# A vision block on one NeuronCore: one of six products of the first feed-forward pass handed to ScalarE and GpSimd

## The chip, the cores and the metric

The kernel runs on one core of a Trainium2 chip. The metric is the device time of one execution in microseconds (us). The engines are PE (TensorE, matmuls), DVE (VectorE), ACT (ScalarE), POOL (GpSimd) and SP (SyncE, which here only issues DMAs). Each runs its own instruction stream in order; between engines the kernel waits on semaphores.

## What is computed

The reference, cut to what matters here. The first function gives 32 images of 256 rows; with a class token in front each image has 257 tokens of 256 channels. Attention follows, and then the feed-forward part with quantised activations and weights:

```python
def _act_fake_quant(x, clip_factor):
    scale = jax.nn.sigmoid(clip_factor) * jnp.max(jnp.abs(x)) / QMAX
    return jnp.clip(_ste_round(x / scale), -QMAX - 1.0, QMAX) * scale

h = _L0_tok_ref(x, L0_tok_scharr)                        # edges of the grey image
h = jnp.concatenate([broadcast(cls_tok), h], axis=1)
h = h + _L0_attn_ref(_layernorm(h), ...)
# feed-forward on _layernorm(h); H = 256 channels, I = 704 inner channels
xq   = _act_fake_quant(x, clip_x[0])
gate = jnp.einsum('bsh,ih->bsi', xq, _weight_fake_quant(w_gate))
up   = jnp.einsum('bsh,ih->bsi', xq, _weight_fake_quant(w_up))
h    = _act_fake_quant(jax.nn.silu(gate) * up, clip_down[0])
out  = jnp.einsum('bsi,hi->bsh', h, _weight_fake_quant(w_down))
```

The second quantisation needs the largest magnitude of `silu(gate) * up` over all tokens. So no token can be finished before all of them have been through the first two matrices, and the feed-forward part is made of two passes.

## The kernel before

The attention part comes first and is not touched. It leaves the normalised-to-be tokens in SBUF (`h2`).

The first feed-forward pass handles the 8192 image tokens as 16 blocks of 512 (`NB`, `TB`). A block has four token tiles of 128 (`TT`) and, on the inner side, six tiles of 128 channels (`IT`), the last of them only 64 wide. Each engine has a function that is called for n = 0 to 17 (`pipe`), with the work of different blocks in one step:

- block n: the four token tiles are normalised and quantised to int8 (`xi`), tiles 0 and 1 by ACT (`normalise`, L1428), tiles 2 and 3 by POOL (L1395). POOL then converts all four to bf16 (`xb`, L1399), after it has waited for ACT.
- block n-1: PE transposes them into the PSUM tile `XP` (`turn_x`, L1675), after its own matmuls for k=3 of block n-2. ACT copies them to SBUF (`place_x`, L1436), after the silu of k=4.
- block n-2: for k = 0 to 5 PE computes gate and up of inner tile k (`gate_up`, L1658: two matmuls of 512 tokens for each) into `GU[k % 3]`, a pair of PSUM banks; there are three pairs. ACT applies silu to the gate half (L1450), into one of four slots of `silu`. DVE multiplies the slot by the up half in PSUM (L1558), into the block's tile `h` in SBUF. DVE then takes the largest magnitude of that tile (`largest`, L1547). The maximum of k is issued behind the product of k+1, so that it never waits for the product just in front of it.

PE may fill `GU[k % 3]` only when the product of k-3 has been made (`prod_done`): this is the ring that couples PE, ACT and DVE. ACT may refill a slot of `silu` when the product four before is made. When a block's six products are there, SP saves the first eight blocks to DRAM, and the tiles `hb` of block b are reused by block b+2.

After the last maximum, DVE and PE form the scale of the second quantisation, and the second pass (`pipe2`) scales, converts, multiplies by the third matrix and writes the result. It is not touched, except that a buffer of it, `hq[0]`, is idle during the first pass.

Of the kernel before, what the change touches and what calls it, by code (L numbers as in the profile page):

```python
# [35 lines left out]
IT = (I + P - 1) // P  # L36
# [37 lines left out]
def vit_tower(nc, x, cls_tok, scharr, w_qkv, b_qkv, w_out, b_out, clip_x, clip_down,  # L74
# [8 lines left out]
    with ctx:  # L83
# [1179 lines left out]
        gu_done, silu_done = sem("gu_done"), sem("silu_done")  # L1263
        prod_done = sem("prod_done")
        pmax_done = sem("pmax_done")
# [19 lines left out]
        def on(b):  # L1285
            return not isinstance(b, int) or 0 <= b < NB

        def pipe(eng, step):
# [49 lines left out]
        def _(sp):  # L1338
            def save(n, par):
                b = n - 2  # L1340
                if on(b) and b < NR - 2:
                    waitb(sp, prod_done, b, IT, IT)
                    for d, ps, ks in parts(b):
                        sp.dma_start(d, hb[par][ps, ks, :]).then_inc(h_saved[par], 16)
# [4 lines left out]
            sp.wait_ge(gu_done, NB * IT)  # L1349
            sp.wait_ge(prod_done, NB * IT)  # L1350

# [28 lines left out]
        @block.gpsimd  # L1380
        def _(pool):
            for i, w in enumerate(hb + hkept):
                if i:
                    pool.wait_ge(s_pad, i)
                nc.gpsimd.memset(w[IW[-1]:P, IT - 1, :], 0.0).then_inc(s_pad, 1)
            pool.wait_ge(s_pad, NPAD)
            def quantise(n, par):

                if on(n):
                    waitb(pool, xq_t, n - 2, 1, 1)  # L1390
                    if n == 0:
                        pool.wait_ge(c_step, C_COEF)
                    for t in range(2, TT):
                        i = tile_of(n, t, 1)
                        nc.gpsimd.tensor_scalar(xi[par][:, t, :], h2f[:, tile_of(n, t, D)], rstd2[:, i], nbias[:, i],  # L1395
                                                ALU.mult, ALU.add).then_inc(xquant, 1)
                    waitb(pool, xquant, n, 3, 2)
                    waitb(pool, xnorm_act, n, 2, 2)
                    nc.gpsimd.tensor_scalar(xb[par][:, :, :], xi[par][:, :, :], 1.0, 0.0,  # L1399
                                            ALU.mult, ALU.add).then_inc(xquant, 1)  # L1400

            pipe(pool, quantise)

        @block.scalar
        def _(act):
# [15 lines left out]
            def normalise(b, par, t):  # L1421

                if on(b):
                    if b == 0:
                        act.wait_ge(c_step, C_COEF)
                    waitb(act, xquant, b - 2, 3, 3)
                    i = tile_of(b, t, 1)
# [10 lines left out]
            def first(n, par):  # L1438
# [5 lines left out]
                if on(bG):  # L1444
                    for k in range(IT):
                        waitb(act, gu_done, bG, IT, k + 1)
                        j = IT * bG + k
                        if j >= NSI:
                            act.wait_ge(prod_done, j - NSI + 1)
                        nc.scalar.activation(silu[0:IW[k], j % NSI, :], GU[k % 3][0:IW[k], 0, :], ACT.Silu,  # L1450
                                             scale=gsc[0:IW[k], k:k + 1]).then_inc(silu_done, 1)
                        if k in (0, 2):
                            normalise(n, par, k // 2)
                        if k == 4:
                            place_x(bT, 1 - par)
                else:
                    for t in range(2):
                        normalise(n, par, t)
                    place_x(bT, 1 - par)
# [28 lines left out]
        def _(dve):  # L1488
# [49 lines left out]
            def first(n, par):  # L1538
                b = n - 2
                if on(b):  # L1540
                    h = h_of(b, par)
                    def largest(k):

                        waitb(dve, prod_done, b, IT, k + 1)
                        if b == 0 and k == IT - 1:
                            dve.wait_ge(s_pad, NPAD)
                        last = nc.vector.tensor_reduce(pmax[:, b:b + 1, k:k + 1], h[:, k:k + 1, :], AX.X, ALU.max,  # L1547
                                                       apply_absolute_value=True)
                        if k == IT - 1:
                            last.then_inc(pmax_done, 1)  # L1550

                    if b == 0:
                        class_products()
                    if 2 <= b < NR:
                        dve.wait_ge(h_saved[par], 32 * (b // 2))
                    for k in range(IT):
                        waitb(dve, silu_done, b, IT, k + 1)
                        nc.vector.tensor_tensor(h[0:IW[k], k, :], silu[0:IW[k], (IT * b + k) % NSI, :],  # L1558
                                                GU[k % 3][0:IW[k], 1, :], ALU.mult).then_inc(prod_done, 1)
                        if k >= 1:  # L1560
                            largest(k - 1)
                    largest(IT - 1)
                    if b == 0:
# [3 lines left out]

            dve.wait_ge(pmax_done, NB)
            go(nc.vector.tensor_reduce(hsc[:, :], pmax[:, :, :].rearrange("p b k -> p k b"), AX.X, ALU.max))
# [59 lines left out]
        def _(pe):  # L1629
# [38 lines left out]
            def turn_x(b, par):  # L1668

                if on(b):  # L1670
                    waitb(pe, xquant, b, 3, 3)
                    waitb(pe, xqT_ready, b - 1, 1, 1)
# [6 lines left out]
            def first(n, par):  # L1679
# [60 lines left out]
```

## Time and profile before

| | |
|---|---|
| three timed runs | 1146.64, 1149.0, 1153.44 us (median 1149.0) |
| the profiled execution | 1149.57 us, of which the span shows 1147.9 |
| PE busy | 988.3 us (86%) |
| DVE busy | 818.0 us (71%) |
| ACT busy | 686.0 us (60%) |
| POOL busy | 535.2 us (47%) |

The shares are means over three very different stages: attention up to about 928 us, the first feed-forward pass up to 1055, the second up to the end. What the change is worth is read from the middle one. "Busy" counts the time in which at least one instruction of the engine is under way; consecutive instructions of an engine overlap a little, so a duration is slightly longer than the distance between two starts.

### The profile page before, as it was taken

How to read it: one execution, taken by the hardware profiler on the slowest of the kernel's cores; microseconds unless marked ns; L12 is line 12 of the kernel's file. 1: busy time of each engine (PE TensorE's matmuls, PEld its weight loads, DVE VectorE, ACT ScalarE, POOL GpSimd, SP SyncE). 2: the span in 40 equal slices, each digit the busy share in tenths (PEclk: the TensorE clock that was granted, in tenths of full speed). 3: DMA queues.
4: the chain of work that ended last, by engine and by line, in shares of the span. 5: the costliest groups of instructions: out<-in, count | busy, mean ns of one | idle time of the engine just before them, and what ended most of it. 6: DMA issues, size and time to landing. Idle time of an engine off the chain costs nothing. (4 is left out here: it accounts for less than half of the span.)

```text
span 1147.9 us, 28206 instructions
## 1 busy us (share of the span) xinstructions
PE 988.3 (86%) x9731; PEld 707.8 (62%) x9742; DVE 818.0 (71%) x1969; ACT 686.0 (60%) x1171; POOL 535.2 (47%) x685
## 2 busy tenths in 40 slices
PE   6768988899999999999999999999888978887776
PEld 5446766666666776766667767667666743333454
DVE  3465566667777777777777776777665569998787
ACT  1345655556666666666666666666553347885776
POOL 6345555555656566556565665566443242220000
PEclk8788999989999999999999999999998999998878
DMA  7665555545556555555555555544432005501873
GB/s 193 148 150 137 142 140 133 136 122 139 130 139 153 144 140 146 149 142 129 137 147 149 144 144 149 144 129 106 104 86 62 13 2 202 202 1 51 275 251 121
DMA packets 154480, 152.92 MB, mean 133 GB/s; under 512 B 26639, under 2 KB 150836, under 8 KB 152372
## 3 DMA queue, kind: packets, MB, share of 16 engines
q1 hardware_dynamic: 152328, 151.87, 49.0%
q8 instruction: 35, 0.57, 0.2%
q10 hardware_dynamic: 2092, 0.27, 0.2%
q14 instruction: 25, 0.20, 0.1%
HBM read 67.49 MB, written 28.35 MB: 83 GB/s over the span
## 5 line engine op out<-in xcount | busy, mean ns | idle before, releaser
L577 ACT ACTIVATE prob<-ST 128x772 f32<-128x772 f32 x256 | 209.3, 818 | 150.8 <-PE ST L1022 144.1
L788 DVE TENSOR_REDUCE mneg<-SX 128x2 f32<-128x258 f32 x256 | 108.0, 422 | 150.8 <-PE SX L1008 150.4
L1005 PE MATMUL SX<-kst,qst 96*128 96x257 bf16 (+1 forms) x1024 | 161.1, 251 | 24.8 <-DMA qst<-qpart 15.0
L790 DVE TENSOR_REDUCE mneg<-SX 128x2 f32<-128x514 f32 x256 | 174.3, 681 | 0.0
L1022 PE MATMUL ST<-qst,kst 98*128 98x256 bf16 (+2 forms) x1536 | 138.9, 223 | 12.1 <-DMA qst<-mpart 11.8
L1008 PE MATMUL SX<-mask_s,ident_b 128*128 128x256 bf16 x512 | 143.0, 279 | 0.0
L462 POOL TENSOR_SCALAR_AFFINE_SELECT prob<-prob 128x1016 f32<-128x1016 f32 x128 | 142.2, 1111 | 0.0
L1022 PEld LDWEIGHTS ST<-qst,kst 98*128 98x128 bf16 x1536 | 121.3, 99 | 29.6 <-DMA qst<-mpart 11.0
L1005 PEld LDWEIGHTS SX<-kst,qst 96*128 96x128 bf16 x1024 | 92.1, 99 | 73.1 <-issue 37.7
L1041 PE MATMUL G<-prob,vaug 128*32 128x256 f32 (+2 forms) x3072 | 117.2, 282 | 20.3 <-POOL prob L462 19.4
L1041 PEld LDWEIGHTS G<-prob,vaug 128*32 128x32 f32 x3072 | 83.2, 111 | 54.3 <-POOL prob L462 26.3
L510 POOL TENSOR_TENSOR gray<-xin 128x512 f32<-128x512 f32 x32 | 40.7, 1272 | 118.2 <-ACT xin L657 118.2
L487 POOL TENSOR_TENSOR kpart<-kqr,kpart 128x512 bf16<-128x512 f32 x32 | 37.0, 1156 | 101.3 <-ACT kpart L629 101.3
L1450 ACT ACTIVATE work<-GU,gsc 128x512 f32<-128x512 f32 x96 | 65.4, 685 | 23.7 <-PE GU L1658 23.4
L460 POOL TENSOR_TENSOR tick<-half 128x2 f32<-128x2 f32 x128 | 29.8, 233 | 100.9 <-ACT prob L577 100.8
L1060 PE MATMUL M<-gst,cw 102*32 102x256 f32 x1024 | 74.1, 406 | 0.8 <-ACT habs L607 0.8
L1711 PE MATMUL GU<-wdT,hq 128*128 128x256 bf16 x384 | 55.2, 313 | 22.5 <-ACT hq L1478 22.5
L1073 PE MATMUL M<-xT,wqkv 128*128 128x256 f32 x256 | 74.0, 412 | 0.0
L1084 PE MATMUL M<-xT,wqkv 128*128 128x256 f32 x256 | 73.0, 407 | 0.1
L1658 PE MATMUL GU<-work,wgT 128*128 128x512 bf16 (+1 forms) x185 | 56.3, 383 | 18.9 <-ACT work L1436 8.8
L598 ACT ACTIVATE qpart<-M,bq 128x256 bf16<-128x256 f32 x64 | 30.3, 473 | 60.2 <-PE M L1084 60.2
L482 POOL TENSOR_TENSOR kqr<-kqr,kpart 128x512 f32<-128x512 f32 x32 | 37.2, 1162 | 61.0 <-ACT kqr L589 61.0
(232 smaller groups left out, 2079.1 us busy)
## 6 DMA issues: line engine op xcount, KB each, us to landing
kst<-kpart SPq DMA_DIRECT2D x192, 128.5 KB, 2.5
xin<-in_x SPq DMA_DIRECT2D x32, 768.0 KB, 5.7
gst<-gray_dram SPq DMA_DIRECT2D x96, 256.0 KB
qst<-qpart SPq DMA_DIRECT2D x192, 128.0 KB, 2.4
h_dram<-hb SPq DMA_DIRECT2D x8, 1280.0 KB, 4.6
gray_dram<-gray SPq DMA_DIRECT2D x32, 256.0 KB, 3.3
result<-oy SPq DMA_DIRECT2D x32, 256.0 KB, 3.1
hb<-h_dram SPq DMA_DIRECT2D x5, 1280.0 KB, 6.4
```

The source lines that it names most:

```text
L462: nc.gpsimd.affine_select(p, p, [[0, 4], [-1, 2], [1, P - 1]], ALU.is_ge, 0.0, base=1, channel_multiplier=-1).then_inc(sel_done, 1)
L577: nc.scalar.activation(prob[:, g % 2, 2 * (u % 2):2 * (u % 2) + 2, 0:QEND], ST[:, :, 0:QEND], ACT.Exp).then_inc(exp_done, 1)
L788: nc.vector.tensor_reduce(mneg[:, 0, u // 4, 0, at], SX[:, :, S0:S0 + P + 1], AX.X, ALU.max, negate=True)
L790: nc.vector.tensor_reduce(mneg[:, 1, u // 4, 0, at], SX[:, :, S1:S1 + T], AX.X, ALU.max, negate=True).then_inc(max_done, 1)
L1005: mm(SX[:, r, at:at + k], qst[par][0:SR, 2 * u + r, P * t:P * t + P], kst[par][0:SR, 2 * u + r, 0:k], start=t == 1, stop=False)
L1008: last = mm(o, ident_b[:, :], mask_s[:, :, :], start=False, stop=True)
L1022: last = mm(ST[0:KEYS[k], r, QAT[k]:QAT[k] + QN[k]], kst[par_][:, i, KFIRST[k]:KFIRST[k] + KEYS[k]], qst[par_][:, i, Q0[k]:IMG], start=Tru ...
L1041: last = mm(o, vaug[par_][0:KEYS[k], k, head_at(4 * g + j), :], prob[0:KEYS[k], g % 2, j, QAT[k]:QAT[k] + QN[k]], start=k == 0, stop=k == ...
L1060: last = mm(M[1][32 * j:32 * j + 32, IMG * f:IMG * f + IMG], cw[:, f, :], gst[:, 4 * t + j, :], start=True, stop=True)
L1073: last = mm(M[m][:, 0:IMG], wqkv[:, c, D + P * m:D + P * m + P], xT[:, c, 1:T], start=c == 0, stop=c == KC - 1)
L1084: last = mm(M[0][:, 0:IMG], wqkv[:, c, P * m:P * m + P], xT[:, c, 1:T], start=c == 0, stop=c == KC - 1)
L1450: nc.scalar.activation(silu[0:IW[k], j % NSI, :], GU[k % 3][0:IW[k], 0, :], ACT.Silu, scale=gsc[0:IW[k], k:k + 1]).then_inc(silu_done, 1)
```

## The change

Call the product of inner tile k in a block "product k".

- Product 1 (`KP`) leaves DVE. ACT copies the up half of `GU[1]` from PSUM to SBUF right behind the silu of k=1 (`up`, laid over the idle `hq[0]`, two buffers by block parity). POOL multiplies it with the silu. The PSUM pair of k=1 is free for k=4 when the copy is done (`up_copied`); the slot of `silu` is free when POOL's product is made (`prod_pool`).
- Of the four token tiles, ACT normalises one (before two) and POOL three (before two). POOL's product stands between its normalises and its conversion.
- DVE takes the maxima over two inner tiles at a time: 0 and 1 behind product 3, 2 and 3 behind product 4, 4 and 5 behind product 5.
- Whoever waited for product 1 through `prod_done` now waits through `prod_pool`: DVE's maximum, ACT's silu of k=5, SP's save.

```diff
+        KP = 1
+        BY_DVE = tuple(k for k in range(IT) if k != KP)
+        up = hq[0][:, 0:4, :].rearrange("p k t -> p (k t)").bitcast(fp32).rearrange("p (i t) -> p i t", i=2)
...
+        def wait_product(eng, b, k):
+            if 0 <= b < NB:
+                if k == KP:
+                    eng.wait_ge(prod_pool, b + 1)
+                else:
+                    eng.wait_ge(prod_done, len(BY_DVE) * b + BY_DVE.index(k) + 1)
...
             def quantise(n, par):
+                b = n - 2
                 if on(n):
                     waitb(pool, xq_t, n - 2, 1, 1)
-                    for t in range(2, TT):
+                    for t in range(1, TT):
                         i = tile_of(n, t, 1)
                         nc.gpsimd.tensor_scalar(xi[par][:, t, :], h2f[:, tile_of(n, t, D)], rstd2[:, i], nbias[:, i],
                                                 ALU.mult, ALU.add).then_inc(xquant, 1)
+                if on(b):
+                    if 2 <= b < NR:
+                        pool.wait_ge(h_saved[par], 32 * (b // 2))
+                    waitb(pool, up_copied, b, 1, 1)
+                    waitb(pool, silu_done, b, IT, KP + 1)
+                    waitb(pool, pmax_done, b - 2, IT // 2, 1)
+                    nc.gpsimd.tensor_tensor(h_of(b, par)[:, KP, :], silu[:, (IT * b + KP) % NSI, :],
+                                            up[:, par, :], ALU.mult).then_inc(prod_pool, 1)
+                if on(n):
+                    waitb(pool, xquant, n, 4, 3)
+                    waitb(pool, xnorm_act, n, 1, 1)
                     nc.gpsimd.tensor_scalar(xb[par][:, :, :], xi[par][:, :, :], 1.0, 0.0,
...
                         nc.scalar.activation(silu[0:IW[k], j % NSI, :], GU[k % 3][0:IW[k], 0, :], ACT.Silu,
                                              scale=gsc[0:IW[k], k:k + 1]).then_inc(silu_done, 1)
-                        if k in (0, 2):
-                            normalise(n, par, k // 2)
+                        if k == 0:
+                            normalise(n, par, 0)
+                        if k == KP:
+                            waitb(act, prod_pool, bG - 2, 1, 1)
+                            nc.scalar.copy(up[:, par, :], GU[k % 3][:, 1, :]).then_inc(up_copied, 1)
...
                     def largest(k):
-                        waitb(dve, prod_done, b, IT, k + 1)
+                        for i in (k, k + 1):
+                            wait_product(dve, b, i)
...
+                        nc.vector.tensor_reduce(pmax[:, b, k:k + 2], h[:, k:k + 2, :], AX.X, ALU.max,
+                                                apply_absolute_value=True).then_inc(pmax_done, 1)
...
-                    for k in range(IT):
+                    for k in BY_DVE:
                         waitb(dve, silu_done, b, IT, k + 1)
                         nc.vector.tensor_tensor(h[0:IW[k], k, :], silu[0:IW[k], (IT * b + k) % NSI, :],
                                                 GU[k % 3][0:IW[k], 1, :], ALU.mult).then_inc(prod_done, 1)
-                        if k >= 1:
-                            largest(k - 1)
-                    largest(IT - 1)
+                        if k in (3, 4):
+                            largest(2 * (k - 3))
+                    largest(IT - 2)
...
-                        if k >= 3:
-                            waitb(pe, prod_done, bG, IT, k - 2)
+                        if k == KP + 3:
+                            waitb(pe, up_copied, bG, 1, 1)
                         else:
-                            waitb(pe, prod_done, bG - 1, IT, IT - 2 + k)
+                            wait_product(pe, bG if k >= 3 else bG - 1, (k - 3) % IT)
```

The order of DVE's instructions for one block before. `hb1` is the block's tile of products, `GU0` to `GU2` are the three PSUM pairs, and the rows are products 0 to 5 (L1558) and the maxima (L1547):

```order
L1558 TENSOR_TENSOR hb1<-work,GU0 128x512 [waits silu_done,h_saved1]
L1558 TENSOR_TENSOR hb1<-work,GU1 128x512 [waits silu_done]
L1547 TENSOR_REDUCE pmax<-hb1 128x1 [waits prod_done]
L1558 TENSOR_TENSOR hb1<-work,GU2 128x512 [waits silu_done]
L1547 TENSOR_REDUCE pmax<-hb1 128x1 [waits prod_done]
L1558 TENSOR_TENSOR hb1<-work,GU0 128x512 [waits silu_done]
L1547 TENSOR_REDUCE pmax<-hb1 128x1 [waits prod_done]
L1558 TENSOR_TENSOR hb1<-work,GU1 128x512 [waits silu_done]
L1547 TENSOR_REDUCE pmax<-hb1 128x1 [waits prod_done]
L1558 TENSOR_TENSOR hb1<-work,GU2 64x512 [waits silu_done]
L1547 TENSOR_REDUCE pmax<-hb1 128x1 [waits prod_done] x2
```

The same block in the changed kernel (products L1586, maxima L1577):

```order
L1586 TENSOR_TENSOR hb1<-work,GU0 128x512 [waits silu_done,h_saved1]
L1586 TENSOR_TENSOR hb1<-work,GU2 128x512 [waits silu_done]
L1586 TENSOR_TENSOR hb1<-work,GU0 128x512 [waits silu_done]
L1577 TENSOR_REDUCE pmax<-hb1 128x2 [waits prod_pool,prod_done]
L1586 TENSOR_TENSOR hb1<-work,GU1 128x512 [waits silu_done]
L1577 TENSOR_REDUCE pmax<-hb1 128x2 [waits prod_done]
L1586 TENSOR_TENSOR hb1<-work,GU2 64x512 [waits silu_done]
L1577 TENSOR_REDUCE pmax<-hb1 128x2 [waits prod_done]
```

Between the two products that use `GU0` (0 and 3) stood product 1, maximum 0, product 2 and maximum 1; now product 2 alone stands there. All three maxima come behind product 3.

ACT's order for one block in the changed kernel, from the silu of k=0 to that of k=5 (silus L1477, normalise L1455, the new copy L1483, `place_x` L1463):

```order
L1477 ACTIVATE work<-GU0,gsc 128x512 [waits prod_done,gu_done]
L1455 ACTIVATE oy1<-h2,mean2,rstd2 128x256 [waits xquant]
L1477 ACTIVATE work<-GU1,gsc 128x512 [waits prod_done,gu_done]
L1483 COPY hq0<-GU1 128x512 [waits prod_pool]
L1477 ACTIVATE work<-GU2,gsc 128x512 [waits prod_done,gu_done]
L1477 ACTIVATE work<-GU0,gsc 128x512 [waits prod_done,gu_done]
L1477 ACTIVATE work<-GU1,gsc 128x512 [waits prod_done,gu_done]
L1463 COPY work<-XP 128x1024 [waits gu_done,xq_t]
L1477 ACTIVATE work<-GU2,gsc 64x512 [waits prod_pool,gu_done]
```

Before, there was no copy behind the second silu, and a second normalise stood between the silus of k=2 and k=3. PE's order is the same as before, and only one of its waits differs: k=4 waits for the copy.

## Rows read from the trace of the kernel before

**Rows 1.** Busy time by stretch: each engine's busy us and instructions, PE clock, DMA share, GB/s.
```profile
975.00:1000.00 25.00, 21.40 (x115) 9.32 (x116) 25.00 (x43) 20.39 (x33) 6.64 (x10) 1.00 0.54 213
```

**Rows 2.** Waits in 938 to 1056 us: total us, times, longest.
```profile
PE GU L1658 <- ACT work L1436: 8.4, 12, 0.7
PE GU L1658 <- DVE hb L1558: 5.8, 11, 1.2
DVE hb L1558 <- ACT work L1450: 0.5, 2, 0.3
```

**Rows 3.** DVE's maxima and products by line: duration in ns, min/median/max.
```profile
L1547 DVE TENSOR_REDUCE pmax<-hb x60: 662/668/680, 941.6 to 1011.7; 128x1 f32<-128x512 f32 x60
...
L1558 DVE TENSOR_TENSOR hb<-work,GU x60: 664/667/689, 940.0 to 1010.5; 128x512 f32<-128x512 f32 x50, 64x512 f32<-64x512 f32 x10
```

**Rows 4.** DVE in order of time: start us, duration; first products of blocks 0, 1, 15; the end.
```profile
939.97 0.69 DVE L1558 TENSOR_TENSOR hb<-work,GU 128x512 f32<-128x512 f32 x1 [0.16 <-ACT work L1450]
...
947.95 1.28 DVE L1558 TENSOR_TENSOR hb<-work,GU 128x512 f32<-128x512 f32 x2
...
1047.96 1.26 DVE L1558 TENSOR_TENSOR hkept<-work,GU 128x512 f32<-128x512 f32 x2
...
1055.21 0.34 DVE L1569 TENSOR_REDUCE hsc<-pmax 128x6 f32<-128x102 f32 x1
```

**Rows 5.** One step of the first pass in order of time, all engines.
```profile
997.96 1.26 DVE L1558 TENSOR_TENSOR hb<-work,GU 128x512 f32<-128x512 f32 x2
998.37 0.69 ACT L1450 ACTIVATE work<-GU,gsc 128x512 f32<-128x512 f32 x1
998.68 0.60 PE L1658 MATMUL GU<-work,wgT 128*128 128x512 bf16 x2 [0.35 <-DVE hb L1558]
998.96 0.59 ACT L1428 ACTIVATE oy<-h,mean,rstd 128x256 int8<-128x256 f32 x1
...
999.70 1.04 POOL L1399 TENSOR_SCALAR oy<-oy 128x1024 bf16<-128x1024 int8 x1 [5.03 <-ACT oy L1428]
999.76 0.69 ACT L1450 ACTIVATE work<-GU,gsc 128x512 f32<-128x512 f32 x1 [0.21 <-PE GU L1658]
...
1000.34 0.67 DVE L1547 TENSOR_REDUCE pmax<-hb 128x1 f32<-128x512 f32 x1
...
1001.65 1.00 ACT L1436 COPY work<-XP 128x1024 bf16<-128x1024 bf16 x1
...
1002.71 0.60 PE L1658 MATMUL GU<-work,wgT 128*128 128x512 bf16 x2 [0.70 <-ACT work L1436]
```

**Rows 6.** Block 0, in order of time: a silu and the product that waits for it.
```profile
940.24 1.39 ACT L1450 ACTIVATE work<-GU,gsc 128x512 f32<-128x512 f32 x2
...
940.96 0.69 DVE L1558 TENSOR_TENSOR hb<-work,GU 128x512 f32<-128x512 f32 x1 [0.31 <-ACT work L1450]
```

**Rows 7.** DVE: a wide maximum by line (ns), and three instructions of the second pass.
```profile
L689 DVE TENSOR_REDUCE wd_sc<-xin x1: 1612/1612/1612, 910.2 to 910.2; 128x2 f32<-128x1408 f32 x1
...
1079.42 0.69 DVE L1603 TENSOR_TENSOR oy<-GU,sd_row 128x512 f32<-128x512 f32 x1 [1.27 <-PE GU L1711]
1080.15 1.22 DVE L1609 TENSOR_TENSOR oy<-oy,h 128x1024 f32<-128x1024 f32 x1
1081.29 1.66 DVE L1593 TENSOR_SCALAR hkept<-hkept,hsc 128x512 int8<-128x512 f32 x4
```

**Rows 8.** Instructions by line (ns): ACT's copies from PSUM, POOL's two-input operation, POOL's normalises.
```profile
L615 ACT COPY yun<-G x64: 566/584/585, 110.2 to 910.5; 128x512 f32<-128x512 f32 x64
...
L487 POOL TENSOR_TENSOR kpart<-kqr,kpart x32: 1153/1156/1160, 57.6 to 862.1; 128x512 bf16<-128x512 f32 x32
...
L1395 POOL TENSOR_SCALAR oy<-h,rstd,mean x32: 553/555/584, 932.9 to 1029.8; 128x256 int8<-128x256 f32 x32
```

**Rows 9.** The saves among the DMA issues: count, KB, us to landing.
```profile
h_dram<-hb SPq DMA_DIRECT2D x8, 1280.0 KB, 4.6
```

**Rows 10.** Before block 0, in order of time.
```profile
934.07 1.04 POOL L1399 TENSOR_SCALAR oy<-oy 128x1024 bf16<-128x1024 int8 x1
...
935.17 0.62 PE L1675 MATMUL XP<-ident_b,oy 128*128 128x128 bf16 x8 [0.69 <-POOL oy L1399]
```

More of the change, by code:

```diff
@@ L1263, in vit_tower @@
         gu_done, silu_done = sem("gu_done"), sem("silu_done")
-        prod_done = sem("prod_done")
+        prod_done, prod_pool, up_copied = sem("prod_done"), sem("prod_pool"), sem("up_copied")
+        KP = 1
+        BY_DVE = tuple(k for k in range(IT) if k != KP)
+        up = hq[0][:, 0:4, :].rearrange("p k t -> p (k t)").bitcast(fp32).rearrange("p (i t) -> p i t", i=2)
         pmax_done = sem("pmax_done")
@@ L1286, in on, with wait_products @@
             return not isinstance(b, int) or 0 <= b < NB
+        def wait_product(eng, b, k):
[4 more added lines that the diff above has]
+                    eng.wait_ge(prod_done, len(BY_DVE) * b + BY_DVE.index(k) + 1)
+        def wait_products(eng, b):
+            if 0 <= b < NB:
+                eng.wait_ge(prod_pool, b + 1)
+                eng.wait_ge(prod_done, len(BY_DVE) * (b + 1))
         def pipe(eng, step):
@@ L1341, in save @@
                 if on(b) and b < NR - 2:
-                    waitb(sp, prod_done, b, IT, IT)
+                    wait_products(sp, b)
                     for d, ps, ks in parts(b):
@@ L1349, in _ @@
             sp.wait_ge(gu_done, NB * IT)
-            sp.wait_ge(prod_done, NB * IT)
+            wait_products(sp, NB - 1)
             def fetch(i):
@@ L1396, in quantise @@
                                                 ALU.mult, ALU.add).then_inc(xquant, 1)
-                    waitb(pool, xquant, n, 3, 2)
-                    waitb(pool, xnorm_act, n, 2, 2)
+                if on(b):
[9 more added lines that the diff above has]
+                    waitb(pool, xnorm_act, n, 1, 1)
                     nc.gpsimd.tensor_scalar(xb[par][:, :, :], xi[par][:, :, :], 1.0, 0.0,
@@ L1425, in normalise @@
                         act.wait_ge(c_step, C_COEF)
-                    waitb(act, xquant, b - 2, 3, 3)
+                    waitb(act, xquant, b - 2, 4, 4)
                     i = tile_of(b, t, 1)
@@ L1448, in first @@
                         if j >= NSI:
-                            act.wait_ge(prod_done, j - NSI + 1)
+                            wait_product(act, (j - NSI) // IT, (j - NSI) % IT)
                         nc.scalar.activation(silu[0:IW[k], j % NSI, :], GU[k % 3][0:IW[k], 0, :], ACT.Silu,
                                              scale=gsc[0:IW[k], k:k + 1]).then_inc(silu_done, 1)
-                        if k in (0, 2):
-                            normalise(n, par, k // 2)
+                        if k == 0:
[3 more added lines that the diff above has]
+                            nc.scalar.copy(up[:, par, :], GU[k % 3][:, 1, :]).then_inc(up_copied, 1)
                         if k == 4:
@@ L1456, in first @@
                 else:
-                    for t in range(2):
-                        normalise(n, par, t)
+                    normalise(n, par, 0)
                     place_x(bT, 1 - par)
@@ L1542, in largest @@
                     def largest(k):
-                        waitb(dve, prod_done, b, IT, k + 1)
-                        if b == 0 and k == IT - 1:
+                        for i in (k, k + 1):
+                            wait_product(dve, b, i)
+                        if b == 0 and k == IT - 2:
                             dve.wait_ge(s_pad, NPAD)
[L1547 to L1550, printed above, removed]
+                        nc.vector.tensor_reduce(pmax[:, b, k:k + 2], h[:, k:k + 2, :], AX.X, ALU.max,
+                                                apply_absolute_value=True).then_inc(pmax_done, 1)
                     if b == 0:
@@ L1566, in _ @@
             pipe(dve, first)
-            dve.wait_ge(pmax_done, NB)
+            dve.wait_ge(pmax_done, NB * IT // 2)
             go(nc.vector.tensor_reduce(hsc[:, :], pmax[:, :, :].rearrange("p b k -> p k b"), AX.X, ALU.max))
@@ L1670, in turn_x @@
                 if on(b):
-                    waitb(pe, xquant, b, 3, 3)
+                    waitb(pe, xquant, b, 4, 4)
                     waitb(pe, xqT_ready, b - 1, 1, 1)
```

## The prediction

> **What bounds the kernel now.** I first split the span by stage. Up to about 928 us the attention part runs, which the change leaves alone; the first feed-forward pass runs from its first product at 939.97 to its last maximum at 1055.21, and the second pass follows. In the first pass the view of busy time by stretch shows VectorE busy 25.00 of 25.00 us, PE 21.4, ScalarE 20.4, GpSimd 6.6 [rows 1]. The waits say the same: VectorE waited twice for a silu, 0.5 us in all, while PE waited for VectorE's products and for ScalarE's copy [rows 2]. So VectorE sets the pace: 16 steps (one block of 512 tokens each) of 12 instructions, six products and six maxima, each lasting 0.67 us [rows 3]. They overlap a little. From the first product of block 1 (947.95) to that of block 15 (1047.96) are 14 steps in 100.01 us [rows 4]: 7.144 us a step, 0.595 us an instruction start to start.
>
> The change takes work from that engine, so the next question is what else closes a loop through a step. PE may compute product k only when product k-3 has left the PSUM pair that both use. I read one step in order of time [rows 5], calling its six products p0 to p5. p0 starts at 997.96, and PE's group k=3, which overwrites p0's pair, at 998.68: 0.72 later. Its silu starts at 999.76, 1.08 later, after four matmuls. From the start of a silu to the product that waited for it are 0.72 us (940.24 to 940.96, [rows 6]). So p3 can never start sooner than 0.72 + 1.08 + 0.72 = **2.52 us after p0**. Today nobody sees that: between p0 and p3 VectorE has p0, p1, max 0, p2, max 1, which is 5 x 0.595 = 2.98 us.
>
> **The change part by part.**
> *VectorE's work.* It loses one product a step (-0.60) and does three maxima over two tiles for six over one. One tile of 512 takes 0.67 [rows 3]; 1408 elements in two rows take 1.612 [rows 7]. That is (1.612 - 0.667) / 896 = 1.05 ns an element, so 1024 last about 1.21 us. Start to start, another instruction over 1024 elements gives 1.14 (1080.15 to 1081.29, [rows 7]); I take 1.14 for a two-tile maximum, with 1.13 and 1.21 as bounds. The last maximum of a step now stands directly behind p5 and waits for p5's own end. In the rows of before, a maximum that follows a product waits for the product before that one, and costs nothing. A product-like instruction whose successor waits for it shows 0.73 start to start (1079.42 to 1080.15), of which it lasts 0.69 [rows 7]; for p5, which lasts 0.67, that is 0.71 in place of 0.60. Bounds: 0.60 and 0.73. The sum of VectorE's work is 4 x 0.60 + 0.71 + 3 x 1.14 = 6.53 us a step, 0.61 less than now.
>
> On that wait the Trainium skill, VectorE: DVE Perf Modes, section The DRAIN you can't avoid, says that the pipe is emptied after every instruction and that a semaphore after each costs nothing extra. By it p5 would cost 0.60 and the result below would be 1.8 us less; the rows (0.60 against 0.73) disagree, and I go by them.
>
> *VectorE's order.* It is now p0, p2, p3, max 0+1, p4, max 2+3, p5, max 4+5: p0 and p3 are 2 x 0.60 = 1.20 us apart in work. The loop through PE and ScalarE still needs 2.52, since its three edges are untouched. So VectorE must stand still for 1.32 us in each step, which is more than the 0.61 that it saved. The rest of the step lies behind p3 in one row on VectorE: 0.60 + 1.14 + 0.60 + 1.14 + 0.71 + 1.14 = 5.33. Step: 2.52 + 5.33 = **7.85 us against 7.14, +0.71**.
>
> *Does another wait come later than this one?* PE's k=0 of the next block waits for the copy of transposed tokens, at 1002.71, 4.75 after p0; plus 1.08 and 0.72 its p0 could start at 6.55 [rows 5], before 7.85. p2 needs the silu of k=2. In the new schedule, counted from the old p0: silu 0 starts at 4.75 + 1.08 = 5.83 and holds ScalarE for 0.59 (998.37 to 998.96, [rows 5]), the normalise for 0.49 (a duration of 0.59 less the 0.10 by which ScalarE's instructions overlap), silu 1 for 0.59, the new copy for 0.59. Silu 2 starts at 8.09, so p2 starts at 8.81, 0.96 after the new p0. That is later than its turn (0.60) but within the 2.52, so it costs nothing more; if that cover were gone it would be 0.36 a step.
>
> *ScalarE.* It loses one normalise (0.49) and gains a copy of 128x512 out of PSUM, 0.58 by the nearest row [rows 8]. In sum six silus, one normalise, two copies: 6 x 0.59 + 0.49 + 0.59 + 0.90 (1.00 at 1001.65, less the overlap, [rows 5]) = 5.5 of 7.85 us. The cost of the copy is 0, hidden as above. Behind it on ScalarE stand the silus of k=2 and k=3; the latter is wanted at p0 + 1.80, when ScalarE has been free for nearly 1 us.
>
> *GpSimd.* It gains a third normalise (0.56) and a product. The nearest row for that is a product-like instruction of two inputs at 128x512, 1.156 [rows 8]; I take 1.16. Its work is 3 x 0.56 + 1.16 + 1.04 = 3.9 of 7.85 us. The product starts when the copy has landed. The copy starts at 7.50 and ends at 8.08; GpSimd follows ScalarE by 0.15 (999.55 to 999.70, [rows 5]); so it runs from 8.23 to 9.39, 1.54 after p0. Max 0+1 waits for it, at p0 + 3.12: 1.5 us to spare, so even at twice the price it costs 0. Behind the product stands the conversion of the next block, ended at p0 + 2.6 and wanted by PE a step later. SyncE's saves wait for GpSimd's product too, but p5 comes later anyway, and a save lands in 4.6 us [rows 9], inside a step.
>
> *Start and end.* Before block 0 the conversion (934.07) waits for GpSimd's normalises, the transposes (935.17) for the conversion, and all that follows up to p0 (939.97) for these [rows 4, 10]. A third normalise puts 0.53 in front of it. Behind the last maximum nothing changes.
>
> *Sum.* 16 steps x 0.71 = 11.3 us (the first step has its own waits, and I give it the same), plus 0.5 is 11.8. The profiled execution took 1149.57 (span 1147.9), 0.6 above the median of 1149.0. So 1161.4 for it, and **1161 us** on the median's scale, 1.0% slower. Within this case the bounds are: 7.71 a step (maxima at 1.13, no wait at p5), giving 1159; and 8.1 (maxima at 1.21), giving 1165.
>
> **The rivals.**
> A: *VectorE stays the bound and the gain arrives.* The step is then 6.55, by VectorE's sum and by the second loop alike: -0.59 x 16 + 0.5, or 1140 us. It speaks for it that VectorE is busy for the whole stretch; it decides if p3's silu can be there 1.2 us after p0. Against it is the 2.52 in the rows, of which no edge is shortened. Maxima of two tiles at twice the rate would lead to the same 1140, since the second loop then binds; 1408 elements in 1.61 us speak against that. Chance 0.08.
> B: *the gains and losses cancel.* If some 0.4 of the 1.32 were recovered, because the first loop's edges overlap in a way the rows hide, a step would be 7.45 and the time 1154. Chance 0.07.
> C: *GpSimd's product and VectorE hinder each other.* If each product held VectorE for its full 1.16 us, up to 18.6 us would come on top, 1180. But it runs between p0 + 0.4 and p0 + 1.5, where VectorE mostly waits, and today VectorE's maximum beside the conversion (1000.34) lasts the same 0.67 as elsewhere [rows 3, 5]. The Trainium skill, GPSIMD Engine Reference, section Specifications, says that the two share SBUF interfaces and contend when VectorE has two SBUF inputs or a two-port mode; VectorE's products here read one operand from PSUM, so by it C would cost nothing. Chance 0.03.
> D: *PE's clock falls* because PE's busy share sinks from 21.40 / 25 = 86% to 86% x 7.14 / 7.85 = 78%. At half the clock the 1.08 from PE's start to the silu would at most double: 16 x 1.08 = 17 more, 1178. The granted clock was 1.00 in the stretch in spite of a gap of 0.70 in front of PE in each step [rows 1, 5]. Chance 0.02.
>
> **How the numbers follow.** My forecast has 0.80. What can be told from no change is about 0.5%, or 5.7 us. Slower holds my forecast, C and D: 0.85. B lies at +0.45%, so it is the share of no change, 0.07. Faster is A, 0.08. The forecast's own range with the scatter of the runs (3 us either way) is 1157 to 1166. The range asked for reaches to B on one side and a little beyond the upper bound on the other: 1154 to 1167.
>
> **What would show it.** In the changed profile VectorE's busy time in the stretch falls to about 83%, with an idle time of 1.3 us a step: 0.4 before p2 and 0.9 before p3, each ended by ScalarE's silu. The first product of one block stands 7.85 after that of the block before. The two-tile maximum lasts 1.20 to 1.21, and max 4+5 starts 0.71 after p5. GpSimd's product lasts 1.16 and nobody waits for it. I would be wrong if p3 starts within 1.3 us of p0, or if max 0+1 turns out to wait for GpSimd.

## The result, and the profile after

| | before | changed |
|---|---|---|
| median of 4 runs each | 1148.34 us | 1162.15 us |
| range | 1146.64 to 1153.44 | 1160.65 to 1164.36 |
| profiled execution (span) | 1149.57 (1147.9) | 1162.61 (1160.9) |

The ratio is 1.0116, with a 95% interval of 1.0081 to 1.015: the changed kernel is about 13 us slower. 1161 was forecast, within 1154 to 1167.

The changed kernel's page: span, then busy time of each engine over the whole span.

```profile
span 1160.9 us, 28253 instructions
...
PE 991.9 (85%) x9731; PEld 707.5 (61%) x9742; DVE 810.3 (70%) x1905; ACT 685.5 (59%) x1171; POOL 562.9 (48%) x717
```

DVE's busy time fell by 7.7 us, and the kernel still became slower. The busy time in the same stretch as [rows 1], PE, PE's weight loads, DVE, ACT, POOL, then PE's clock:

```profile
975.00:1000.00 25.00, 19.83 (x101) 8.04 (x102) 21.01 (x26) 17.68 (x29) 12.99 (x18) 1.00 0.48 186
```

DVE was never idle there before; now it works 21.0 of 25 us. POOL's work has doubled. PE's clock is 1.00 as before. The waits of the changed kernel from 938 to 1070 us say for what DVE waits:

```profile
POOL hb L1421 <- ACT hq L1483: 38.4, 10, 4.3
ACT work L1477 <- PE GU L1686: 35.9, 52, 1.5
...
DVE hb L1586 <- ACT work L1477: 12.1, 12, 1.9
...
DVE hkept L1586 <- ACT work L1477: 6.7, 6, 1.2
```

DVE waited 0.5 us for silus before [rows 2]; now it waits 18.8 us. Nobody waits for POOL's product. One step of the changed kernel, engine by engine in order of time (start us, duration): DVE, then ACT, PE and POOL.

```profile
994.44 0.67 DVE L1586 TENSOR_TENSOR hb<-work,GU 64x512 f32<-64x512 f32 x1
995.21 1.22 DVE L1577 TENSOR_REDUCE pmax<-hb 128x2 f32<-128x1024 f32 x1
996.35 1.48 DVE L1586 TENSOR_TENSOR hb<-work,GU 128x512 f32<-128x512 f32 x2
998.88 0.69 DVE L1586 TENSOR_TENSOR hb<-work,GU 128x512 f32<-128x512 f32 x1 [1.05 <-ACT work L1477]
...
998.16 0.69 ACT L1477 ACTIVATE work<-GU,gsc 128x512 f32<-128x512 f32 x1 [1.05 <-PE GU L1686]
...
997.08 0.60 PE L1686 MATMUL GU<-work,wgT 128*128 128x512 bf16 x2 [0.88 <-DVE hb L1586]
...
996.66 1.27 POOL L1421 TENSOR_TENSOR hb<-work,hq 128x512 f32<-128x512 f32 x1 [4.00 <-ACT hq L1483]
```

Product 0 (p0) starts at 996.35. PE's group k=3 follows at 997.08, its silu at 998.16, p3 at 998.88. PE waits for DVE, ACT for PE, DVE for ACT: the ring shows itself in the three brackets. In the step before, p3 started at 990.98, 7.90 us earlier.

### The profile page after: what moved, and what is told of

It reads as the page before. It is cut to its first block and busy times, and to the rows that moved or that the text cites. A ratio compares the mean times of both kernels' runs of the same rounds, so it can differ in the third digit from the quotient of the medians.

```text
span 1160.9 us, 28253 instructions
## 1 busy us (share of the span) xinstructions
PE 991.9 (85%) x9731; PEld 707.5 (61%) x9742; DVE 810.3 (70%) x1905; ACT 685.5 (59%) x1171; POOL 562.9 (48%) x717
## 5 line engine op out<-in xcount | busy, mean ns | idle before, releaser
L510 POOL TENSOR_TENSOR gray<-xin 128x512 f32<-128x512 f32 x32 | 40.8, 1274 | 118.9 <-ACT xin L657 118.8
L1477 ACT ACTIVATE work<-GU,gsc 128x512 f32<-128x512 f32 x96 | 66.0, 688 | 35.9 <-PE GU L1686 35.9
L482 POOL TENSOR_TENSOR kqr<-kqr,kpart 128x512 f32<-128x512 f32 x32 | 37.0, 1156 | 63.0 <-ACT kqr L589 63.0
L1095 PE MATMUL M<-wqkv,xT 128*128 128x256 f32 x256 | 65.8, 402 | 0.0
```

## Where the 13 us lie

From here on I compare the first pass by itself, since single executions differ by several us elsewhere. "Stage" is the time from the first product of block 0 to the instruction behind the last maximum (before: 939.97 to 1055.21, [rows 4]). "Step" is the distance of p0 to the next block's p0. For the changed kernel the rows of DVE in order of time are:

```profile
939.70 0.69 DVE L1586 TENSOR_TENSOR hb<-work,GU 128x512 f32<-128x512 f32 x1 [0.17 <-ACT work L1477]
...
948.96 1.28 DVE L1586 TENSOR_TENSOR hb<-work,GU 128x512 f32<-128x512 f32 x2
...
1059.86 1.30 DVE L1586 TENSOR_TENSOR hkept<-work,GU 128x512 f32<-128x512 f32 x2
...
1067.88 0.33 DVE L1597 TENSOR_REDUCE hsc<-pmax 128x6 f32<-128x102 f32 x1
```

| part of the span | before | changed | difference |
|---|---|---|---|
| attention, up to POOL's first memset of the pass | 928.19 | 926.81 | -1.38 |
| from there to p0 of block 0 | 11.78 | 12.89 | +1.11 |
| block 0 | 7.98 | 9.26 | +1.28 |
| blocks 1 to 14 | 100.01 | 110.90 | +10.89 |
| block 15 up to the last maximum | 7.25 | 8.02 | +0.77 |
| behind the last maximum | 92.69 | 93.02 | +0.33 |
| span | 1147.9 | 1160.9 | +13.0 |

So nearly all of it is in the steps, and the stage takes 128.2 us where it took 115.2.

## The experiments

My theory: the step is set by the loop through one PSUM pair, p0, PE's k=3, its silu, p3 (2.53 us), plus everything that stands behind p3 on DVE. The rivals: the hand-over to ACT and POOL costs something of its own, or DVE and POOL hinder each other.

| kernel | stage us | step us | ratio to before (95%) |
|---|---|---|---|
| before | 115.2 | 7.14 | |
| changed | 128.2 and 127.4 | 7.90 | 1.0116 (1.0081 to 1.015) |
| pool_product_twice | 129.9 | 7.90 | 1.0095 (1.0058 to 1.0132) |
| pairs_only | 126.0 | 7.83 | 1.0096 (1.0058 to 1.0133) |
| max23_behind_p5 | 130.8 | 8.17 | 1.0116 (1.0055 to 1.0177) |
| max45_behind_p2 | 124.7 | 7.70 | 1.0069 (1.0036 to 1.0102) |
| pairs_only_max45_behind_p0 | 114.1 | 7.05 and 7.04 | 1.0004 (0.9976 to 1.0032) |
| max45_behind_p0 | 111.9 | 6.84 | 0.9957 (0.9928 to 0.9986) |
| max45_norm_late | 111.1 | 6.84 | 0.9966 (0.9941 to 0.9992) |
| max45_norm_late_warm | 111.0 | 6.84 | 0.9971 (0.9951 to 0.9991) |
| max_2_1_3 | 108.5 | 6.63 | 0.9922 (0.9888 to 0.9956) |

The column gives the step that recurs: inside an execution it repeats within about 0.02 us, apart from the first blocks (0, in some kernels also 1 and 2) and one or two in the middle (8 and 9). The whole time scatters by several us from run to run, so the step is the sharper measure.

### Is it the order on DVE? The last maximum behind the next product 0

```diff
                     for k in BY_DVE:
                         ...
-                        if k in (3, 4):
-                            largest(2 * (k - 3))
-                    largest(IT - 2)
+                        if k == 0 and b > 0:
+                            largest(IT - 2, b - 1)
+                        if k in (3, 4):
+                            largest(2 * (k - 3))
+                    if b == NB - 1:
+                        largest(IT - 2)
```

> The changed kernel with one edit: the two-tile maximum 4+5 of a block is issued behind the next block's product 0 instead of in front of it. VectorE's order per step is then p0, max 4+5 of the block before, p2, p3, max 0+1, p4, max 2+3, p5. Theory (the ring through one PSUM pair makes p3 start no sooner than 2.53 us after p0, and what stands behind p3 adds up in a row): the 1.13 us of that maximum now fill the idle time. A step is 2.53 + 0.60 + 1.13 + 0.59 + 1.13 + 0.60 = 6.58 us by that loop; ScalarE's row (PE's k=0 at p0 + 4.77, silu 0 1.07 later, silu 2 2.11 after it, p2 0.75 after that, then p3, max, p4, max, p5, p0) takes 13.35 us for two steps, 6.68. So 6.7 us a step against 7.92 in the changed kernel and 7.14 before: about 1144 us, some 4 us below the kernel before. Rival 1 (the hand-over to ScalarE and GpSimd itself costs the 0.7 us a step): the place of a maximum changes little, 1160. Rival 2 (two-tile maxima are dear in themselves): the same, 1160.

Measured: median 1143.91 us, ratio 0.9957, step 6.84 (6.7 expected). One instruction moved by one place gives back the whole 13 us and some more. Both rivals fall as main causes: hand-over, copy and two-tile maxima are all still there. The step is 0.14 longer than I had worked out, and the rows show why. DVE in order of time, then PE and ACT in the same step:

```profile
1020.85 1.27 DVE L1587 TENSOR_TENSOR hkept<-work,GU 64x512 f32<-64x512 f32 x2
1022.04 1.20 DVE L1578 TENSOR_REDUCE pmax<-hkept 128x2 f32<-128x1024 f32 x1
1023.55 1.37 DVE L1587 TENSOR_TENSOR hkept<-work,GU 128x512 f32<-128x512 f32 x2 [0.31 <-ACT work L1477]
...
1027.69 1.27 DVE L1587 TENSOR_TENSOR hkept<-work,GU 64x512 f32<-64x512 f32 x2
...
1021.57 0.60 PE L1690 MATMUL GU<-work,wgT 128*128 128x512 bf16 x2
...
1022.45 0.59 PE L1690 MATMUL GU<-work,wgT 128*128 128x512 bf16 x2
...
1022.81 1.39 ACT L1477 ACTIVATE work<-GU,gsc 128x512 f32<-128x512 f32 x2
```

p5 (1020.85) frees the pair for k=2 (1021.57). PE takes its groups in order, so k=3 comes 0.88 behind it (1022.45), although p0 has long freed its own pair. Silu 3 follows 1.07 later, p3 0.72 after that, at 1024.24 (the second of the two at 1023.55). From p3 to the next p5 (1027.69) DVE works without a gap for 3.45. The loop is 0.72 + 0.88 + 1.07 + 0.72 + 3.45 = 6.84.

### The same maximum one place later

The edit is the same, with `if k == 2` in place of `if k == 0`.

> The same as the run before it, but the maximum 4+5 of the block before stands behind the next block's product 2 instead of product 0. Theory: it still fills the idle time in front of p3, but p2 waits for ScalarE's silu of k=2 (p2 at 8.70 us after the last p0), and the 1.13 us then come behind that wait: 8.70 + 0.60 + 1.13 + 0.60 + 1.13 + 0.59 + 1.13 + 0.60 = 14.48 us for two steps, 7.24 a step, about 1152 us. If only the loop p0 to p3 counted and not ScalarE's row, this would be as fast as the run before it (1143 to 1144).

Measured: step 7.70, ratio 1.0069. It is worse than behind p0, as expected, but by 0.86 and not by 0.5. What I had worked out through ACT's row was not what bound. DVE's rows of one step:

```profile
1002.52 1.27 DVE L1587 TENSOR_TENSOR hb<-work,GU 64x512 f32<-64x512 f32 x2
1005.04 0.69 DVE L1587 TENSOR_TENSOR hb<-work,GU 128x512 f32<-128x512 f32 x1 [1.25 <-ACT work L1477]
1005.65 1.21 DVE L1578 TENSOR_REDUCE pmax<-hb 128x2 f32<-128x1024 f32 x1
1006.78 0.68 DVE L1587 TENSOR_TENSOR hb<-work,GU 128x512 f32<-128x512 f32 x1
```

p5 starts at 1002.52 and the next p2 at 1005.04, 2.52 later: the same loop, by another pair (k=2 uses the pair of k=5). From p2 to the next p5 DVE has p2, max 4+5, p3, max 0+1, p4 and max 2+3: 0.61 + 1.13 + 0.60 + 1.13 + 0.59 + 1.13 = 5.19, and 2.52 + 5.19 = 7.71. So the ring can bind at another pair too, not only at that of p0 and p3.

### Did giving away product 1 matter?

In this kernel everything is as before but for the maxima:

```diff
-                        if k >= 1:
-                            largest(k - 1)
-                    largest(IT - 1)
+                        if k in (3, 4):
+                            largest(2 * (k - 3))
+                    largest(IT - 2)
```

> The kernel before with one part of the change alone: maxima over two tiles, at the places where the changed kernel has them (0+1 behind product 3, 2+3 behind product 4, 4+5 behind product 5). All six products stay on VectorE; no copy, no product on GpSimd, normalises two and two. Theory: the loop p0 to p3 (2.53 us) leaves room for product 1, so giving it away gained nothing; a step is again 2.53 + 0.60 + 1.13 + 0.59 + 1.13 + 0.77 + 1.13 = 7.9 us, the stage from first product to last maximum some 127.5 us (115.2 before, 128.2 in the changed kernel), the time about 1161. Rival (the hand-over to ScalarE and GpSimd costs something of its own): clearly below 7.9 a step.

Measured: step 7.83 with all six products on DVE, against 7.90 with five. Stage 126.0, ratio 1.0096. DVE's rows of one step:

```profile
1001.14 1.87 DVE L1559 TENSOR_TENSOR hb<-work,GU 128x512 f32<-128x512 f32 x3
1003.67 0.69 DVE L1559 TENSOR_TENSOR hb<-work,GU 128x512 f32<-128x512 f32 x1 [0.66 <-ACT work L1450]
...
1007.13 0.67 DVE L1559 TENSOR_TENSOR hb<-work,GU 64x512 f32<-64x512 f32 x1
1007.83 1.22 DVE L1548 TENSOR_REDUCE pmax<-hb 128x2 f32<-128x1024 f32 x1
1008.97 1.87 DVE L1559 TENSOR_TENSOR hb<-work,GU 128x512 f32<-128x512 f32 x3
```

Three products now stand between 1001.14 and the wait, and p3 is again 2.53 after p0. The wait is shorter by just the product that was kept. Nearly the whole loss of the change is thus in the place of the maxima. The 0.07 less than in the changed kernel lies at p5: the maximum behind it starts 0.70 later here (1007.13 to 1007.83), 0.77 later there (994.44 to 995.21).

> As the run before it (all products on VectorE), with the maximum 4+5 of a block behind the next block's product 0. Theory: p0 and p3 are then 3 x 0.60 + 1.13 = 2.93 us of VectorE's work apart, more than 2.53, as are p5 and the next p2; nothing waits and the step is VectorE's sum, 6 x 0.595 + 3 x 1.13 = 6.97 us against 7.14 before. Stage about 112.7 us, time about 2.5 us below the kernel before. It tells how much of the gain of the reordered kernel (6.84 a step) is from the hand-over: 0.13 us a step.

The edit puts the last of these maxima behind the next p0. Measured: ratio 1.0004, step 7.05 in blocks 1 to 8 and 7.04 in blocks 10 to 13. DVE's sum (6.97 expected) is reached in blocks 9 and 14 alone. In the early blocks p0 also waits for the save of two blocks earlier, long done, and stands 0.68 behind p5 (1.36 for the two, the second lasting 0.69):

```profile
991.81 1.36 DVE L1559 TENSOR_TENSOR hb<-work,GU 64x512 f32<-64x512 f32 x2
```

Later on there is no such wait and p0 stands 0.59 behind p5, but the step is hardly shorter, 7.04. DVE and ACT in such a block:

```profile
1034.10 1.27 DVE L1559 TENSOR_TENSOR hkept<-work,GU 64x512 f32<-64x512 f32 x2
...
1036.42 1.95 DVE L1559 TENSOR_TENSOR hkept<-work,GU 128x512 f32<-128x512 f32 x3
...
1035.90 0.69 ACT L1450 ACTIVATE work<-GU,gsc 128x512 f32<-128x512 f32 x1 [0.25 <-PE GU L1662]
1036.48 0.59 ACT L1428 ACTIVATE oy<-h,mean,rstd 128x256 int8<-128x256 f32 x1
1036.97 0.68 ACT L1450 ACTIVATE work<-GU,gsc 128x512 f32<-128x512 f32 x1
```

p5 (1034.10) frees the pair for k=2 (PE at 1034.82), silu 2 follows at 1035.90, the second normalise of this kernel at 1036.48, silu 3 at 1036.97, and p3 at 1037.68: 3.58 us after p5. From there to the next p5 (1041.14) DVE works for 3.46; together 7.04. In the early blocks p3 comes 3.60 behind p5, by this row and by DVE's own with the wait for the save alike. So DVE's sum doesn't bind here; a loop with the second normalise in it does. In block 14, where no normalise is left to do, the step is 6.97.

Next to `max45_behind_p0` (6.84) this kernel shows what the hand-over is worth in a good order: 0.2 us a step. The normalise that went to POOL has a part in that; how much is not shown by itself.

### Removing the wait at p5

Product 5 is moved in front of the maximum 2+3, so that the last maximum no longer stands right behind the product it needs.

```diff
-                        if k in (3, 4):
-                            largest(2 * (k - 3))
-                    largest(IT - 2)
+                        if k == 3:
+                            largest(0)
+                    largest(2)
+                    largest(IT - 2)
```

> The changed kernel with product 5 moved in front of the maximum 2+3 (order p0, p2, p3, max 0+1, p4, p5, max 2+3, max 4+5). It takes away the wait of the maximum 4+5 for the product just in front of it (0.77 us start to start in place of 0.60). If that were all: 7.73 us a step, 3 us less, 1159. Theory: p5 needs the silu of k=5, which starts 4.60 us after p0 and lets p5 start at 5.32, while VectorE would be there at 4.85; both maxima then follow: 5.32 + 0.60 + 1.13 + 1.13 = 8.18 us a step, 4.5 us more, about 1166.

Measured: step 8.17 (8.18 expected). The stage is 130.8, 2.6 us longer than in the changed kernel's first profile; the median of 1162.76 does not show it, with an interval of over 1% on the ratio. DVE in order of time:

```profile
1013.83 0.69 DVE L1586 TENSOR_TENSOR hb<-work,GU 128x512 f32<-128x512 f32 x1 [1.26 <-ACT work L1477]
1014.43 1.21 DVE L1577 TENSOR_REDUCE pmax<-hb 128x2 f32<-128x1024 f32 x1
1015.57 0.68 DVE L1586 TENSOR_TENSOR hb<-work,GU 128x512 f32<-128x512 f32 x1
1016.61 0.68 DVE L1586 TENSOR_TENSOR hb<-work,GU 64x512 f32<-64x512 f32 x1 [0.37 <-ACT work L1477]
1017.22 2.33 DVE L1577 TENSOR_REDUCE pmax<-hb 128x2 f32<-128x1024 f32 x2
```

The small wait at p5 is gone, but p5 now comes before its silu is there (0.37 idle), and both maxima have moved behind it.

### POOL's product made twice

```diff
+                    nc.gpsimd.tensor_tensor(spare[:, :], silu[:, (IT * b + KP) % NSI, :],
+                                            up[:, par, :], ALU.mult).then_inc(twin, 1)
                     nc.gpsimd.tensor_tensor(h_of(b, par)[:, KP, :], silu[:, (IT * b + KP) % NSI, :],
                                             up[:, par, :], ALU.mult).then_inc(prod_pool, 1)
```

> The changed kernel in which GpSimd makes its product twice in each block, first into an idle buffer, then into the block's tile. It adds 1.25 us a step on GpSimd (12.99 of 25 us busy now). Theory (GpSimd's product is off the critical path): the real product ends 2.85 us after p0 and the maximum 0+1 wants it at 3.13, so nothing changes: 1162 within 2 us. Rival (GpSimd's work holds VectorE or delays the maximum): up to 1.25 x 16 = 20 us more, 1182.

Measured: step 7.90, unchanged, and the ratio 1.0095. Busy times from 975 to 1000 us, in the order PE, weight loads, DVE, ACT, POOL:

```profile
975.00:1000.00 25.00, 19.20 (x98) 7.88 (x101) 21.08 (x26) 17.68 (x29) 16.47 (x19) 1.00 0.50 197
```

POOL is busy for 16.5 us in place of 13.0, and DVE for the same 21. Neither the length of POOL's product nor its presence beside DVE costs anything in a steady step. Blocks 0 to 2 took 9.52, 9.17 and 8.09 here, longer than in the changed kernel, and make up the 1.7 us of the stage. In block 0 the maximum 0+1 does wait for POOL, for 0.72 us:

```profile
944.56 1.22 DVE L1582 TENSOR_REDUCE pmax<-hb 128x2 f32<-128x1024 f32 x1 [0.72 <-POOL hb L1426]
```

Block 1 has another reason: PE's granted clock was 1.00 from 943 to 950, 0.50 from 951 to 954 and 0.99 from 954 to 962, and p3 came 3.22 behind p0 (949.75 to 952.97) in place of 2.53. Why the clock fell there is not shown.

### ACT's row, and PE's clock at the start

> The changed kernel with the maximum 4+5 behind the next product 0 (6.84 us a step), and ScalarE's one normalise moved from behind the silu of k=0 to behind the silu of k=3. In that kernel a chain of two steps takes 13.68 us: p5, PE's k=2, k=3, transposes, k=4, silu 4, copy of tokens, k=0, silu 0, normalise, silu 1, copy, silu 2, p2, p3, max, p4, max, p5. The normalise is 0.49 of it, and behind silu 3 ScalarE waits 0.62 for PE anyway. Theory: 0.25 less a step, 6.6, where the loop p0 to p3 (6.58) is next; stage 108.5 us, time about 1140. Rival (VectorE and ScalarE are limited by something else, such as their sharing of PSUM): 6.84 stays.

Measured: step 6.84, unchanged; ratio 0.9966. The chain of two steps that I had worked out was not the one that binds. Its length (13.68 for two) agreed with the measured step, which had misled me. The loop named above (p5, k=2, k=3, silu 3, p3) has the same length and holds no normalise. DVE, PE and ACT of this kernel:

```profile
1021.68 1.27 DVE L1587 TENSOR_TENSOR hkept<-work,GU 64x512 f32<-64x512 f32 x2
...
1025.07 0.69 DVE L1587 TENSOR_TENSOR hkept<-work,GU 128x512 f32<-128x512 f32 x1 [0.17 <-ACT work L1477]
...
1022.41 0.60 PE L1690 MATMUL GU<-work,wgT 128*128 128x512 bf16 x2
...
1023.28 0.59 PE L1690 MATMUL GU<-work,wgT 128*128 128x512 bf16 x2
...
1024.35 0.69 ACT L1477 ACTIVATE work<-GU,gsc 128x512 f32<-128x512 f32 x1 [0.17 <-PE GU L1690]
```

p5 1021.68, k=2 1022.41, k=3 1023.28, silu 3 1024.35, p3 1025.07: 3.39 again, now with ACT waiting for PE.

> As the run before it, with 22 in place of 12 filling matmuls on PE (their result is not used) ahead of the first pass. In the changed kernel PE idled 2.2 us before the first transposes, its granted clock was 0.77 in the 15 us up to 941, and block 0 took 9.26 us where it took 7.98 before. Theory: the third normalise on GpSimd opened that gap, and PE then ran at the lower clock; with the gap filled block 0 takes no more than 7.6 us and its first product comes up to 1 us earlier. Later steps as in the run before it. Rival (the lower clock comes from elsewhere): no difference.

Measured: ratio 0.9971 against 0.9966, no gain. PE's granted clock from 926 to 941 us was 0.94 against 0.77, and block 0 took 7.04 against 7.18; so block 0 was short already with the lower mean clock. From POOL's first memset (922.26) to the first product (935.51) were 13.25 us, against 12.48 without the added matmuls: more was lost ahead of block 0 than gained in it. The clock in block 0 was the open point of one more run:

> The changed kernel once more, on the same chip as the run before it. Steps of 7.90 us as in its first profile are expected by every theory. Open is block 0, which took 9.26 us there against 7.98 in the kernel before: if the third normalise on GpSimd causes that by way of PE's clock, it is above 9 again; if the moment at which the clock rises falls differently in each execution, it may be anything from 7.5 to 9.5.

Measured: steps of 7.90 again, ratio 1.01 (1.0043 to 1.0157), block 0 in 8.43. PE's transposes ahead of block 0, in the changed kernel's first profile and in this one:

```profile
934.48 1.03 PE L1703 MATMUL XP<-ident_b,oy 128*128 128x128 bf16 x8 [2.16 <-POOL oy L1426]
```

```profile
936.45 0.62 PE L1703 MATMUL XP<-ident_b,oy 128*128 128x128 bf16 x8 [1.25 <-POOL oy L1426]
```

In the first PE had waited 2.16 us and the eight transposes take 1.03, in the second 1.25 us and 0.62; the granted clock from 928 to 941 us was 0.74 and 0.87 (0.87 in the kernel before). In block 0 PE's matmuls of 512 tokens last 0.63 us up to about 941 in the first and 0.38 in the second. From POOL's first memset to p0 are 12.89 us in the first and 12.34 in the second. The same kernel shows both, so some 0.8 of the 1.28 us of block 0, and 0.55 of the 1.11 ahead of it, depend on the execution. Two profiles can't say how often.

### A version that beats both

The maxima are cut into tiles 0+1 (behind p3), tile 2 (behind p4) and tiles 3+4+5 (behind the next p0):

```diff
-                        if k == 0 and b > 0:
-                            largest(IT - 2, b - 1)
-                        if k in (3, 4):
-                            largest(2 * (k - 3))
+                        if k == 0 and b > 0:
+                            largest(3, IT, b - 1)
+                        if k == 3:
+                            largest(0, 2)
+                        if k == 4:
+                            largest(2, 3)
```

> The changed kernel with the normalise behind silu 3 and with its maxima cut in another way: tiles 0+1 behind product 3, tile 2 alone behind product 4, tiles 3+4+5 in one instruction behind the next block's product 0. Both kernels with the maximum 4+5 there had 6.84 us a step, with or without the normalise in ScalarE's row. Theory, formed from their rows: what binds them is p5, PE's k=2 0.73 later, k=3 0.87 behind it in PE's row, silu 3 1.07, p3 0.72, then 0.60 + 1.13 + 0.60 + 1.13 on VectorE up to p5: 6.85. One tile's maximum (0.60 less before p5, 0.54 more behind p0) shifts the weight: p3 to p5 is 2.86 of work, p5 to p3 3.39, together 6.3; VectorE's sum is 6.4; next is the loop over the copy of tokens (p0, k=0 4.77 later, 1.07, 0.72), 6.56. So 6.56 us a step, 4 us less than the kernels with 6.84. Rival (ScalarE's row or VectorE's instruction rate binds): 6.8 stays.

Measured: median 1140.55 us, ratio 0.9922 (0.9888 to 0.9956), step 6.63 (6.56 expected), stage 108.5. It beats the kernel before by some 9 us and the changed one by some 22. What binds now is another loop. PE and ACT:

```profile
1015.50 0.61 PE L1694 MATMUL GU<-work,wgT 128*128 128x512 bf16 x2 [0.70 <-ACT work L1463]
...
1019.42 0.59 PE L1694 MATMUL GU<-work,wgT 128*128 128x512 bf16 x2
...
1022.13 0.60 PE L1694 MATMUL GU<-work,wgT 128*128 128x512 bf16 x2 [0.70 <-ACT work L1463]
...
1020.48 0.69 ACT L1477 ACTIVATE work<-GU,gsc 128x512 f32<-128x512 f32 x1
1021.07 1.00 ACT L1463 COPY work<-XP 128x1024 bf16<-128x1024 bf16 x1
```

From k=0 (1015.50) PE works without a gap through k=3 and the transposes to k=4 (1019.42); then silu 4 (1020.48), the copy of tokens (1021.07), and k=0 of the next block (1022.13). DVE is not in this loop at all. The next step would be an earlier copy of the tokens; it wasn't tried.

## Why the prediction came out, and what in it was off

- *DVE sets the pace before.* It did, and its busy time fell as said: 21.0 of 25 us is 84%, 83% was forecast.
- *The loop of 2.52 us.* 2.53 measured (996.35, 997.08, 998.16, 998.88). `max45_behind_p0` and `pairs_only` show that it and the row behind p3 are the cause.
- *The row behind p3* was 5.33; it is 5.37. The two-tile maximum lasts 1.212 (1.21 forecast) and takes 1.13 start to start. The term that was mis-sized is p5: 0.77 in place of 0.71, beyond the bound of 0.73 that I had set. With one wait less (`pairs_only`) it is 0.70. So the wait for a product just issued costs, and against VectorE: DVE Perf Modes in the Trainium skill, section The DRAIN you can't avoid, by which a semaphore costs nothing extra, the runs show 0.10 to 0.17 us for it in this place.
- *The step* was forecast at 7.85 and is 7.90. One step (block 8) took 8.25: there the maximum 4+5 starts 1.12 behind p5 (1010.23 to 1011.35) in place of 0.77. `changed_again` has the same step of 8.25, and the three kernels with 6.84 have one of 7.19 or 7.20 there. Its cause is open.
- *p2 at p0 + 0.96* was 0.81 (the second of the two at 996.35, 1.48 for both): the next silu starts 0.46 behind the new copy, where I had 0.59. It lies under the 2.53, so it did nothing. The idle time before p2 is therefore 0.2 and not 0.4 us.
- *POOL's product* took 1.27 and not 1.16; there was a row with that price too, the page's line L510 of POOL, and I had taken the smaller one. It ends 1.58 us after p0 and is wanted at 3.13, and even twice it cost nothing in a steady step. The forecast that VectorE mostly waits beside it was wrong: POOL's product runs from p0 + 0.31 to p0 + 1.58, and p0 and p2 keep VectorE busy up to p0 + 1.48. They last 0.68 and 0.69, as in `pairs_only`, which has no such product on POOL.
- *The start* was forecast at +0.53. Up to the first product it was +1.11, and block 0 took +1.28 where a step's +0.71 had been set for it. In `changed_again`, with PE's clock as in the kernel before, the two were +0.56 and +0.45. So 1.4 of the 2.4 us came in the execution with PE's lower clock only. I had that clock as a rival (D) for the steady steps; there it was 1.00.
- *Sum*: +11.8 forecast, +13.0 in the profiles, +13.8 between the medians. The start with block 0 gave 1.15 more than forecast (2.39 against 1.24) and blocks 1 to 14 gave 0.95 more (10.89 against 14 x 0.71); the other stages, which are the same code, gave 1.05 less, which is chance.
- *Rivals.* A (the gain arrives) fell: it needed p3 within 1.2 us of p0. B (gains and losses cancel) needed a step of 7.45. C (POOL hinders DVE) fell with the doubled product. D (PE's clock falls) did not happen in the steady steps of the changed kernel; what one such step costs is seen in block 1 of `pool_product_twice`, 9.17 for 7.91.

What the prediction did not carry far enough is PE's own row: k=3 stands behind k=2, which waits for p5. At 7.90 a step this loop is hidden; in the repaired order it binds, and two of my later expectations missed it for that reason.

## What to carry to other kernels

Where two engines pass buffers around a ring, work out the time of each pass (here 2.53 us) and keep at least that much of the bound engine's work between the two instructions that use one buffer. Gathering instructions behind that stretch turned full occupancy into waiting here, with and without product 1 (7.90 and 7.83). Taking an instruction out of the stretch shortens it too; product 1 handed over by itself, with the maxima left where they were, was not run. Before work is handed to another engine, test where the remaining work stands: here the place of one maximum decided between +13 and -5 us. When two loops give the same number, an edit that is in only one of them tells which binds.

## What I had not expected of the hardware

- DVE can pay for a wait that is satisfied: in `pairs_only_max45_behind_p0` p5 to p0 took 0.68 us start to start with the wait for an old save and 0.59 without. It need not: in the kernel before, the same wait stands between the last maximum and p0, and p0 follows after 0.59. A maximum directly behind its own product takes 0.77 with two waits on the product counter and 0.70 with one. That the number of waits is the reason was only argued.
- POOL's two-input product of 128x512 took 1.27 us in the pass and 1.156 in another place of the same kernel with other operands [rows 8]. On the page of before L510 has 1.272 and L482, which like L510 reads and writes float32, 1.162; so the type of the data does not decide it.
